# Weight scales by head group through TensorE, tiles one V product ahead, and other places for weight halves and first stores

**Profile.** The page is one execution under the profiler, slowest core; times in us unless marked ns, Lnnn a source line. Parts: engine busy times, 40 slices in busy tenths (PEclk is TensorE's granted clock), DMA queues, the critical chain, the costliest instruction groups (busy, mean ns, idle before and its releaser), DMA issues.

```text
span 1313.2 us, 28666 instructions
## 1 busy us (share of the span) xinstructions
PE 1270.7 (97%) x10712; PEld 698.8 (53%) x10712; DVE 983.1 (75%) x2253; ACT 758.1 (58%) x1303; POOL 838.6 (64%) x568
## 2 busy tenths in 40 slices
PE   6987999999999998999999999999999999999998
PEld 3444444444444444665566566566555665655543
DVE  7675489886556776888888888888888888888221
ACT  5555111112222146888887878878878877877600
POOL 1232133324334236998999999999999999999700
PEclk9988999999999998999999999999999999999999
DMA  7746965633646446576753333343484465432241
GB/s 276 264 131 132 202 190 169 199 121 111 221 149 184 136 118 71 67 116 109 98 149 123 98 114 98 100 153 125 119 197 127 118 173 108 112 93 70 71 142 55
DMA packets 177481, 177.52 MB, mean 135 GB/s; under 512 B 75712, under 2 KB 133056, under 8 KB 177344
## 3 DMA queue, kind: packets, MB, share of 16 engines
q1 hardware_dynamic: 161024, 159.96, 46.4%
q10 hardware_dynamic: 16320, 15.73, 3.7%
HBM read 108.13 MB, written 59.90 MB: 128 GB/s over the span
## 4 chain that ended last, share of the span: by engine, by line
PE 72%; DVE 14%; ACT 4%; issue 4%; DMA 2%; ACTq 2%; POOL 1%; SPq 1%; POOLq 0%; DVEq 0%
PE bank L233 9%; PE bank L234 9%; PE bank L235 9%; PE bank L1509 8%; PE bank L771 8%; PE bank L1148 5%; PE bank L1150 5%; PE bank L1149 5%; PE bank L1537 5%; PE bank L1538 5%; DVE arena L791 3%; DVE arena L1005 2%; ACTq L822 1%; DVE arena L1433 1%; DMA arena<-in_L_attn_wv 1%
## 5 line engine op out<-in xcount | busy, mean ns | idle before, releaser
L1289 POOL TENSOR_TENSOR arena<-arena 128x768 f16<-128x768 f32 x384 | 627.6, 1662 | 66.8 <-DVE arena L1433 61.4
L1364 ACT ACTIVATE arena<-bank 128x512 f32<-128x512 f32 x448 | 262.9, 587 | 73.4 <-PE bank L1509 72.6
L788 DVE CUSTOM_DVE_ANT_0 bank<-bank,arena 128x128 f32<-128x128 f32 (+3 forms) x512 | 241.8, 500 | 75.0 <-PE bank L771 75.0
L1371 ACT ACTIVATE arena<-arena 128x768 f16<-128x768 f32 (+1 forms) x320 | 248.3, 776 | 6.1
L233 PE MATMUL bank<-wslot,xnT_h 128*128 128x512 f16 x640 | 243.3, 380 | 1.4 <-ACT xnT_l L1348 1.2
L234 PE MATMUL bank<-wslot,xnT_h 128*128 128x512 f16 x640 | 242.1, 378 | 0.0
L235 PE MATMUL bank<-wslot,xnT_l 128*128 128x512 f16 x640 | 242.1, 378 | 0.0
L1509 PE MATMUL bank<-arena 98*128 98x128 f16 (+3 forms) x1152 | 221.2, 273 | 6.3 <-DMA arena<-arena 5.0
L771 PE MATMUL bank<-arena 96*128 96x512 f16 (+3 forms) x768 | 221.6, 327 | 5.5 <-DVE arena L791 5.5
L953 POOL TENSOR_TENSOR arena<-arena 128x512 f32<-128x512 f32 x32 | 52.0, 1624 | 227.0 <-DVE arena L1028 220.0
L1148 PE MATMUL bank<-xnT_h,arena 128*128 128x512 f16 x512 | 194.0, 379 | 0.1
(11 more groups left out here) (122 smaller groups left out, 1678.0 us busy)
## 6 DMA issues: line engine op xcount, KB each, us to landing
arena<-v_scr SPq DMA_DIRECT2D x64, 130.0 KB, 2.5
arena<-in_L_attn_x SPq DMA_DIRECT2D x16, 512.0 KB, 8.5
q_scr<-arena ACTq DMA_DIRECT2D x64, 128.0 KB
w_scr<-arena SPq DMA_DIRECT2D x32, 256.0 KB, 2.2
arena<-q_scr SPq DMA_DIRECT2D x64, 128.0 KB, 2.6
arena<-k_scr SPq DMA_DIRECT2D x64, 128.0 KB, 2.5
wslot<-w_scr SPq DMA_DIRECT2D x16, 512.0 KB, 4.4
arena<-in_L_attn_x SPq DMA_DIRECT2D x32, 256.0 KB, 3.1
```

Of the source, the lines that this page charges most:

```text
L1289: nc.gpsimd.tensor_tensor(p_l[:, n % 2, cs], p32[:, cs], p_h[:, n % 2, cs], ALU.subtract).then_inc(s_lop, 1)
L1364: act.activation(p32[:, 512 * u:512 * u + 512], src, ACT.Exp, scale=scale).then_inc(s_exp, 1)
```

**Timings so far.**

- time, median of 3 runs: 1313.24 us (1312.96 to 1315.47)
- profiled execution, its own time: 1315.12 us
- its span: 1313.2 us
- TensorE (PE) busy: 1270.7 us, 97%
- VectorE (DVE) busy: 983.1 us, 75%
- GpSimd (POOL) busy: 838.6 us, 64%
- ScalarE (ACT) busy: 758.1 us, 58%
- DMA: 177.52 MB, mean 135 GB/s

**Task.**

```python
xn = layernorm(x)                      # x: 2 x 1024 x 1024
q, k, v = xn @ wq, xn @ wk, xn @ wv    # 32 heads of 32
q, k = rotary(q), rotary(k)
p = softmax(causal(q @ k.T / sqrt(32)))
w = (nibbles(W_q) - zero) * scale      # 1024 x 1024, groups of 64
out = x + (p @ v) @ wo + xn @ w.T
```

**Change tried.** wq and wk are no longer read whole for one scale each. Each group of eight heads has its own scale, from the 256 columns that the group loads anyway; the maximum over partitions is taken by a TensorE transpose, a VectorE maximum, and a product of ones with a diagonal, in place of GpSimd's all-reduce. The exponential uses its group's scale. In the first stage, statistics are taken by one or two tiles, the first tile of x is loaded in two halves, three buffers hold the halves of x, and the transposes of tile 2t stand after V product t. The unpacked FFN weight is scaled by a bound from its zeros and scales and split at once, without the way through `wf_raw`; VectorE's eight maxima over it fall away. ScalarE makes weight halves ahead of the stores of a chunk. The stores of the last two K chunks stand behind the row maxima of the pairs 1 and 2, and V's first pieces have three buffers.

```diff
-        GROUPS1 = [(0, 2), (2, 2), (4, 2), (6, 2), (8, 4), (12, 4)]
+        GROUPS1 = [(0, 1), (1, 1), (2, 1)] + [(t, 2) for t in range(3, TT - 1, 2)] + [(TT - 1, 1)]
+        def raw_max(dve, g, w):
+            dve.wait_ge(s_raw[w], 32 * (g + 1))
+            return nc.vector.tensor_reduce(wmx[:, QK[g] + w:QK[g] + w + 1], qk_raw[:, w], AX.XY, ALU.max,
+                                           apply_absolute_value=True)
+        def max_to_rows(pe, c0, c1, bank):
+            pe.transpose(bank[0:c1 - c0, 0:P], wmx[:, c0:c1], ident_first).then_inc(s_row, 1)
+        def rows_to_diagonal(dve, chain, k, c0, c1, bank):
+            r = c1 - c0
+            dve.wait_ge(s_row, k + 1)
+            chain(nc.vector.tensor_reduce(top[0:r, 0:1], bank[0:r, 0:P], AX.X, ALU.max))
...
+            nc.vector.tensor_scalar(diagonal[0:r, 0:r], ident_first[0:r, 0:r], top[0:r, 0:1], None,
+                                    ALU.mult).then_inc(s_diag, 1)
+        def diagonal_to_all(pe, k, c0, c1, bank):
+            pe.wait_ge(s_diag, k + 1)
+            pe.matmul(bank[:, P:P + c1 - c0], ones[0:c1 - c0, :], diagonal[0:c1 - c0, 0:c1 - c0],
+                      start=True, stop=True).then_inc(s_all, 1)
         def norm_sync(sp):
-            load_x(0)
+            for k in range(2):
+                sp.dma_start(xt[:, 0, 512 * k:512 * k + 512], x_tiles[0][:, 512 * k:512 * k + 512]).then_inc(s_x0[k], 16)
             load_x(1)
...
-            for n in range(4):
-                load_slab(n)
+            for w in range(2):
+                wv_used(2 * w + 2)
+                load_raw(sp, 0, w)
         def norm_pool(pool):
-            pool.partition_all_reduce(w_absmax[:, 2:3], wmx[:, 4:5], P, RMAX).then_inc(s_wall, 1)
...
-                if t == 14:
-                    pool.wait_ge(s_bgm, 9)
-                    pool.partition_all_reduce(w_absmax[:, 0:2], wmx[:, 13:15], P, RMAX).then_inc(s_all2, 1)
         def norm_pe(pe):
             for t in range(2, 8):
-                if t > 2:
-                    transposes(2 * t - 2)
-                transposes(2 * t - 1)
                 pe.wait_ge(s_th, t + 1)
                 pe.wait_ge(s_tl, t + 1)
                 for n in range(2):
                     wait(pe, s_vl0, 2 * (t - 2) + n + 1)
-                    if t == 7 and n == 1:
-                        transposes(14)
-                        transposes(15)
+                    if t == 5 and n == 1:
+                        pe.wait_ge(s_up, 1)
                     for c in range(IC):
                         ins = v_chunk(t, n, c)
+                        if n == 1 and c == 1:
+                            transposes(2 * t - 1)
+                            if t == 4:
+                                pe.wait_ge(s_vl0, 8)
+                                pe.wait_ge(s_gm, 1)
+                                max_to_rows(pe, QK[0], QK[0] + 2, banks[7])
+                if t == 4:
+                    diagonal_to_all(pe, 1, QK[0], QK[0] + 2, banks[7])
+                transposes(2 * t)
+            transposes(15)
         def qk_dve(dve):
+                if n in RAW_MAX_AT:
+                    rg, rw = RAW_MAX_AT[n]
+                    ins = raw_max(dve, rg, rw)
-                step(nc.vector.tensor_reduce(fmx[:, 2 * k + a:2 * k + a + 1], wa[:, a], AX.X, ALU.max,
-                                             apply_absolute_value=True))
         def qk_pe(pe):
+                if n - 1 in SCALE_AT:
+                    k1 = SCALE_AT[n - 1]
+                    diagonal_to_all(pe, k1 + 1, *SCALE_COLUMNS[k1], banks[4])
...
+                        if n in SCALE_AT and ab == 0 and c == 0:
+                            pe.wait_ge(s_vl0, 16)
+                            pe.wait_ge(s_gm, SCALE_AT[n] + 1)
+                            max_to_rows(pe, *SCALE_COLUMNS[SCALE_AT[n]], banks[4])
         def attn_sync(sp):
             max_rows(0)
-            for n in (NGRP * CH - 2, NGRP * CH - 1):
-                wait(sp, s_rh, 2 * (n + 1))
-                wait(sp, s_rl, 2 * (n + 1))
-                for part, src in ((0, rh), (1, rl)):
-                    for ab in range(2):
-                        chunk_out(sp, n, part, ab, src[:, n % 2, ab])
-                if n == NGRP * CH - 2:
-                    store_piece(0)
             for n in range(PAIRS):
...
                 if n + 1 < PAIRS:
                     max_rows(n + 1)
-                if n + AHEAD - 1 < FIRST_T:
+                if n < 2:
+                    last_of_k(NGRP * CH - 2 + n)
+                if n < FIRST_F - 1:
+                    store_piece(n)
+                if FIRST_F - 1 <= n + AHEAD - 1 < FIRST_T:
                     store_piece(n + AHEAD - 1)
```

More of the change, by code:

```diff
@@ L125, in build @@
         v_first_scale = sb(whole, "v_first_scale", [P, 1], F32)
[L126 to L134, removed]
+        stats = sb(whole, "stats", [P, 2, 2, 6], F32)
+        mv = sb(whole, "mv", [P, 2, 2, 2], F32)
+        ve = sb(whole, "ve", [P, 2, 2], F32)
+        sd = sb(whole, "sd", [P, 2, 2], F32)
+        rstd = sb(whole, "rstd", [P, 2, 2], F32)
+        tmp = sb(whole, "tmp", [P, 2], F32)
+        shift = sb(whole, "shift", [P, 2, 2], F32)
+        wmx = sb(whole, "wmx", [P, PART + 4], F32)
         xnT_h = sb(whole, "xnT_h", [P, IC, TOK], F16)
@@ L165, in build @@
         zero_t, scale_t = words(21568, 1024), words(22592, 1024)
[L166 to L170, removed]
+        xh = [words(at, 512).bitcast(F16).rearrange("p (a e) -> p a e", a=2) for at in (24704, 25216, 26752)]
+        xl = [words(at, 512).bitcast(F16).rearrange("p (a e) -> p a e", a=2) for at in (25728, 26240, 27264)]
+        ones = arena[0:4, 27904:28032]
+        wa = [words(23616, 1024), words(26752, 1024)]
+        zs = words(26752, 256).rearrange("p (k n) -> p k n", k=2)
+        zs_out = words(27008, 256).rearrange("p (k n) -> p k n", k=2)
+        job_out = words(24656, 2048).bitcast(F16).rearrange("p (k r n) -> p k r n", k=2, r=2)
         qk_views = [w.rearrange("(m q a) n -> q a m n", q=P, a=2) for w in (wq, wk)]
@@ L201, in build @@
         s_om = [sem(f"o_{part}_moved") for part in ("high", "low")]
+        s_stat = sem("statistics_ready")
+        s_gm = sem("group_max_ready")
+        s_row = sem("maxima_turned")
+        s_diag = sem("maxima_on_diagonal")
+        s_all = sem("maxima_spread")
+        s_up = sem("group_scale_ready")
         s_oth = sem("oT_high_stored")
@@ L278, in store_v, with load_raw @@
             sp.dma_start(v_scr[0, :, it].rearrange("h p c -> p h c"), v_st[:, it]).then_inc(s_vw0[it], 16)
+        def load_raw(sp, g, w):
+            for a in range(2):
+                sp.dma_start(qk_raw[:, w, 4 * a:4 * a + 4], qk_views[w][:, a, :, g * 256:(g + 1) * 256]
+                             ).then_inc(s_raw[w], 16)
+        def raw_max(dve, g, w):
+            dve.wait_ge(s_raw[w], 32 * (g + 1))
+            return nc.vector.tensor_reduce(wmx[:, QK[g] + w:QK[g] + w + 1], qk_raw[:, w], AX.XY, ALU.max,
+                                           apply_absolute_value=True)
@@ new lines, in group_scale, with split_high @@
+        def group_scale(dve, chain, g):
+            chain(nc.vector.tensor_tensor(exp_scale[:, g:g + 1], w_down[:, QK[g]:QK[g] + 1], w_down[:, QK[g] + 1:QK[g] + 2],
+                                          ALU.mult))
+            return nc.vector.tensor_scalar(exp_scale[:, g:g + 1], exp_scale[:, g:g + 1], 1.0 / (QK_SCALE * XN_SCALE) ** 2,
+                                           float(HD) ** -0.5, ALU.mult, ALU.mult)
+        def split_high(act, g, w):
+            wait(act, s_up, g + 1)
+            for ab in range(2):
+                act.activation(qk_wh[:, w, :, ab, :], qk_raw[:, w].rearrange("p c (m a) -> p a c m", a=2)[:, ab],
+                               ACT.Copy, scale=w_up[:, QK[g] + w:QK[g] + w + 1]).then_inc(s_qwh, 1)
@@ new lines, in split_low @@
+        def split_low(dve, g, w):
+            for ab in range(2):
+                wait(dve, s_qwh, 4 * g + 2 * w + ab + 1)
+                for c4 in range(2):
+                    cs = slice(4 * c4, 4 * c4 + 4)
+                    ins = nc.vector.scalar_tensor_tensor(
+                        qk_wl[:, w, cs, ab, :], qk_raw[:, w, cs].rearrange("p c (m a) -> p a c m", a=2)[:, ab],
+                        w_up[:, QK[g] + w:QK[g] + w + 1], qk_wh[:, w, cs, ab, :], ALU.mult, ALU.subtract)
+            ins.then_inc(s_qwl, 1)
@@ L280, in norm_sync @@
         def norm_sync(sp):
-            slabs = [w.rearrange("(c p) n -> p c n", p=P)[:, 2 * c:2 * c + 2, :] for w in (wq, wk) for c in range(4)]
             def load_x(t):
@@ L324, in norm_sync, with wv_used @@
-            load_slab(7)
-            store_v(sp, 0)
+            def wv_used(c):
+                wait(sp, s_wl, c)
+                if c < IC:
+                    wait(sp, s_vfirst, c)
+                else:
+                    wait(sp, s_v, 2)
+            for k in range(2):
```

(296 more changed lines are left out.)

264 lines of the change are left out of this document (86 added, 178 removed).

**Forecast.** TensorE, busy for 97% of the span, was taken to bound the kernel, so only idle time and half clock could be won. Gains of 14.5 + 2.5 + 6 = 23 us gave 1290 us, range 1283 to 1299.

**Outcome.** The kernel now needs 0.51% more time.

| | before | after |
|---|---|---|
| time, median of 6 runs | 1313.76 us (1312.96 to 1315.47) | 1320.79 us (1318.28 to 1324.61) |
| ratio | 1 | 1.0051, 95% interval 1.0035 to 1.0066 |
| span of the profiled execution | 1313.2 us | 1317.9 us |
| TensorE busy | 1270.7 us | 1272.1 us |
| DMA | 177.52 MB | 160.88 MB |

The kernel became slower by 0.5%. The forecast was 1290 us. TensorE has the same work; its idle time has moved. These are TensorE's longest waits in the kernel after, in the columns of the earlier trace rows.

What follows compares the result with a forecast made beforehand.

Steps and rivals of the forecast that it cites:

- the 5.0 us wait of the second head: Third stage, second head's late row of maxima: 5.0 us wait plus 2.5 us half clock, about 1.5 us stays, 6 us won.
- the V products: First stage: TensorE's 13.6 us waits for GpSimd's low halves go, plus 2 us of clock, less about 1 us: 14.5 us.
- 2.5 us at the start: First matmul, waiting 10.4 us: first tile's statistics no longer wait for a second tile; 2.5 us won, partly kept.
- 1 us was forecast: V products: a new wait of about 1 us for the last transposed tiles, subtracted from that gain.
- The Q and K products: Between the other stages: run without gaps and stay so, though VectorE gets six raw maxima of about 2.28 us.
- The way in which the prediction saw a slower kernel: Q and K products: six maxima stop TensorE, 27 us with half clock; gains lost to other waits; 1317 us; slower 0.03.

**Why the prediction was wrong.**

**The main cause.** The kernel became slower because of when it stores V and K in the third stage, and into which buffer, not because of the scales or the tiles. With the third stage's stores and buffers put back as before, and all else changed, it took 1304.33 us against 1311.32 us for the kernel before on that chip (ratio 0.9943); the whole change had 1.0051. Each ratio is to the kernel before on the same chip. The moved stores, with the third V buffer, thus cost 1.08%, about 14 us, and turn a gain of 0.6% into a loss of 0.5%. Most of it is one wait. The change delays the V stores by one head, all but the last, so that the last two go out together, and it gives the last V piece the buffer into which the first FFN piece is then written. That last store landed 15 us after its issue; VectorE waited 10.5 us for it, TensorE 9.8 us for VectorE, and with the half clock behind it the kernel lost 11.5 us in one head. With only the order of the three buffers changed, so that the first FFN piece waits for an older store, the kernel took 1306.62 us (ratio 0.9962). With the V stores one head earlier and the buffers left, the last store went out alone and landed after 7.1 us, and TensorE waited 1.0 us.

**The step that failed: the moved stores were only counted as a gain.** The prediction said that with K's last stores behind the row maxima the 5.0 us wait of the second head and the half clock behind it would win 6 us. It did not ask what waits for those stores to land, and it put V's later stores and their third buffer at nothing, without a reason. Two things wait. The first FFN piece waits for V's, as just told. And ScalarE waits, ahead of its work on head 2, until all of K's stores have landed, since the space of their source is used anew from there. The kernel before has the same wait in its program, where it cost nothing. In the changed kernel this is the chain of waits there (start, duration):

```profile
494.08 0.57 SPq L889
...
494.69 5.99 DMA k_scr<-arena
...
500.83 0.62 ACT arena L882
...
501.48 0.70 DVE arena L1526
...
502.23 0.60 PE bank L234
```

It cost 3.9 us between heads 2 and 3, with the clock at 0.57 from 502 to 504 us. It cost 9.4 us over two heads where the V stores went out earlier, and 1.4 us where only the buffers were reordered. With K's and V's stores in their old places it cost nothing; no run put K's back alone.

**The 6 us came, but not from where it was put.** TensorE transposes each head's row maxima once, so the starts of these transposes line two traces up. Between those of heads 1 and 2 the changed kernel won 6.8 us on the kernel before. With K's and V's stores back in their old order it won 6.8 us as well. So the move was not needed. Before, SyncE was held by the stores of the weight halves until 475.6 us, as its DMA issues show (start, duration):

```profile
462.23 13.31 SPq L886 DMA_DIRECT2D w_scr<-arena  x4
475.58 1.48 SPq L1163 DMA_DIRECT2D arena<-arena  x2
478.90 2.46 SPq L822 DMA_DIRECT2D k_scr<-arena  x4
```

and K's stores and head 3's loads filled the queues just ahead of the row maxima at 489.8 us. In the changed kernel the weight halves are done earlier and SyncE is free from 464 us on. That this is what freed the queues is read from the traces; no run changed it alone.

**A second step failed, the V products: forecast 14.5 us and 2.5 us at the start, arrived 7.0.** Even without the moved stores the kernel won only 0.6%, about 7 us, and not the 23 us of the forecast, and here is where most of the rest is missing. TensorE's waits for GpSimd's low halves of x, 13.6 us before and 8.4 of it in one, shrank to 1.2 us, as forecast, and the first matmul came 1.4 us earlier. Q's first product began at 127.9 and not 134.9 us. What was left out is how the tiles start. Statistics are now taken by one or two tiles of x, and tile 3's come behind the last weight half on VectorE (38.3 us), so ScalarE normalises tiles 3 and 4 at 42.7 to 47.3 us and only then copies tile 2's transposes. The stretches of the changed kernel (length, busy time of PE, PEld, DVE, ACT and POOL, TensorE's clock, DMA share, GB/s):

```profile
44.00:48.00 4.00, 0.00 (x0) 0.00 (x0) 0.57 (x1) 3.97 (x4) 2.69 (x2) 0.61 0.00 0
48.00:52.00 4.00, 3.68 (x10) 1.36 (x11) 3.19 (x6) 1.28 (x3) 1.56 (x1) 0.54 0.69 200
```

The V product of tile 2 stood 7.3 us and then ran at half clock to 51.9 us. Copying tile 2 first mostly handed the wait on (the stage's waits for x tiles summed to 9.6 and not 10.3 us); that kernel took 1315.52 us, ratio 1.0031. So tile 2's place is not the cause, and what is left is the late normalisation of tiles 3 and 4; no run made that earlier. At the stage's end 1.8 and 1.2 us were waited for the last two tiles, where 1 us was forecast, and Q's first six matmuls ran at half clock and took 2.4 in place of 1.3 us. With the scale products told next, 4.5 of the 7.0 us were left at the row-maximum transpose of head 0.

**The Q and K products stayed without gaps, as forecast.** From 135 to 450 us TensorE was busy for 315.00 of 315 us. The six maxima on VectorE (2.27 us each, the last at 334 us) did not make it wait. The way in which the prediction saw a slower kernel, these maxima stopping TensorE, did not happen. The transposes and products for the scales lengthened TensorE's stream by some 0.5 us for each of three groups.

**The range was too narrow and too sure.** Each gain was taken from a wait seen before, and the change touched buffers and stores whose waits had not been visible because nothing was late.

**What to carry to other kernels.**

When a store is moved later, list all that waits for its landing: who writes over its source, and what shares the buffer. When a rotation of buffers is changed, look at its last use: which piece is in the buffer that the next stage takes first, and when that piece is stored. A wait that costs nothing today does not show in the profile, and is found only in the program's waits.

**What the runs showed of the hardware.**

- In the changed kernel, two V stores of 260 KB, in rows of 65 fp16 values (130 bytes), and the next head's loads behind them, kept the DMA engines full from 650 to 664 us at 34 to 107 GB/s. The trace from 640 to 670 us holds 4586 packets under 512 B of 5870. The second of the pair landed after 15 us, where the median of the kernel's V stores is 8.9. With the V stores one head earlier the same store went out alone and landed after 7.1 us. The Trainium skill, in "DMA: Bandwidth & Descriptors", section Specifications, puts the smallest transfer for line rate at 512 B. The trace agrees in direction: with only the order of the buffers changed, 1977 of 1991 packets were under 512 B from 650 to 656 us, at 47 GB/s, and once the V stores were through, 68 of 364 from 662 to 664 us, at 393 GB/s (columns as in the stretches above):

```profile
662.00:664.00 2.00, 2.00 (x41) 1.40 (x37) 1.10 (x4) 1.28 (x3) 2.00 (x3) 1.00 1.03 393
```

- Full DMA engines did not slow the kernel by themselves: with only the order of the buffers changed, at a mean share of 1.69 to 1.80 from 650 to 654 us, TensorE was busy for 4.00 of 4 us, as nothing that it needed waited for a transfer there.
- In the profiled execution of the changed kernel TensorE waited three times, 2.1 us in all, for rows of maxima to land; 1.9 us were lost near heads 41 to 44. With only the order of the buffers changed that wait doesn't appear. Why is open.
